# Zeros for the experts' buffer: written to its empty rows after routing instead of to all rows at the start, and register loads moved between output tiles

**Trace summary.** How to read it: one execution, slowest core, us unless ns; L and a number is a source line. 1 busy time by engine, 2 the same in 40 slices (tenths; PEclk the granted TensorE clock), 3 DMA queues, 4 the chain that set the end, 5 groups by cost and what they waited for, 6 DMA issues and landing times.

```text
span 2376.8 us, 43960 instructions; the slowest of 8 cores (2349.0 to 2376.8 us)
## 1 busy us (share of the span) xinstructions
PE 2206.8 (93%) x15525; PEld 1399.9 (59%) x15688; DVE 1065.4 (45%) x2176; ACT 693.1 (29%) x1342; POOL 331.3 (14%) x539
## 2 busy tenths in 40 slices
PE   5998988999999999999999899989979999998977
PEld 4665664566646665556444467857756697683433
DVE  5676756666666665566441221121111211211366
ACT  4443542355515552445221102121111211111000
POOL 1110100112101210121111010111101021011230
PEclk9999999999999999999999999999989999999988
DMA  7999967699839895798799489899999899999998
GB/s 121 200 206 211 192 124 160 196 174 155 148 142 205 154 149 134 191 181 154 143 243 236 122 234 174 162 189 188 234 192 192 156 189 213 188 206 189 235 308 300
DMA packets 110701, 444.99 MB, mean 187 GB/s; under 512 B 12416, under 2 KB 12432, under 8 KB 100368
## 3 DMA queue, kind: packets, MB, share of 16 engines
q0 software_dynamic: 76640, 278.47, 68.8%
q1 hardware_dynamic: 33840, 163.59, 19.6%
HBM read 577.84 MB, written 109.05 MB: 289 GB/s over the span
## 4 chain that ended last, share of the span: by engine, by line
PE 66%; DMA 20%; DVE 7%; issue 4%; ACT 1%; another core or an unknown queue 1%; POOL 0%; DVEq 0%; SPq 0%; ACTq 0%; POOLq 0%
PE ps L781 14%; PE ps L737 11%; PE ps L450 10%; PE ps L463 8%; DMA wr<-w_t 7%; PE ps L748 7%; PE ps L424 6%; PE ps L435 6%; DMA wv<-wv_t 3%; DMA out<-acc 2%; DVE FW L1135 2%; DMA eo<-eos 2%; DMA out<-y 1%; DVE Tt L1188 1%; DMA gg<-eo,idx 1%
## 5 line engine op out<-in xcount | busy, mean ns | idle before, releaser
L781 PE MATMUL ps<-wr,gb 128*128 128x512 bf16 x1124 | 254.2, 386 | 36.9 <-DMA wr<-w_t 35.3
L450 PE MATMUL ps<-wv,xT 128*128 128x256 bf16 x2048 | 246.7, 281 | 29.3 <-DMA wv<-wv_t 19.8
L1623 POOL DMA_DIRECT2D wr<-w_t x240 | 128.3, 548 | 874.6 <-PE ps L748 356.4
L737 PE MATMUL ps<-xg,wr 128*128 128x256 bf16 x2048 | 246.2, 274 | 3.3 <-ACT eos L1095 3.2
L748 PE MATMUL ps<-xg,wr 128*128 128x0 bf16 x2048 | 246.1, 274 | 0.0
L463 PE MATMUL ps<-wo,ob 128*128 128x512 bf16 x996 | 230.5, 386 | 16.1 <-DVE y L1315 11.7
L1075 ACT ACTIVATE sil<-ps 128x256 bf16<-128x256 f32 (+2 forms) x160 | 74.6, 470 | 569.6 <-PE ps L737 426.9
L435 PE MATMUL ps<-xT,wq 128*128 128x512 bf16 x978 | 231.9, 379 | 7.1 <-DVE qt L1200 3.7
L450 PEld LDWEIGHTS ps<-wv,xT 128*128 128x128 bf16 x2048 | 202.2, 101 | 61.5 <-issue 33.2
L424 PE MATMUL ps<-xT,wk 128*128 128x512 bf16 x983 | 224.9, 381 | 4.9 <-DMA wk<-wk_t 2.4
L1465 DVE TENSOR_TENSOR gb<-sil,ps 128x256 bf16<-128x256 bf16 (+1 forms) x128 | 62.4, 488 | 367.1 <-PE ps L737 284.4
(11 more groups left out here) (163 smaller groups left out, 2551.5 us busy)
## 6 DMA issues: line engine op xcount, KB each, us to landing
wr<-w_t POOLq DMA_DIRECT2D x240, 512.0 KB, 32.4
wv<-wv_t POOLq DMA_DIRECT2D x64, 512.0 KB, 7.2
wk<-wk_t POOLq DMA_DIRECT2D x64, 512.0 KB, 12.1
wq<-wq_t POOLq DMA_DIRECT2D x64, 512.0 KB, 10.7
xs<-x2T SPq DMA_DIRECT2D x40, 512.0 KB, 16.0
y1d<-y SPq DMA_DIRECT2D x20, 1024.0 KB, 6.5
xst<-xs SPq DMA_DIRECT2D x40, 512.0 KB, 20.4
eo<-eos SPq DMA_DIRECT2D x40, 512.0 KB, 9.8
```

The lines of the kernel that those rows point to most:

```text
L450: ins = t.matmul(self.ps[:, b, (i % 2) * 256:(i % 2 + 1) * 256], self.x_of(q)[:, k, i * 128:(i + 1) * 128], self.wv[:, k * 256:(k + 1) * 2 ...
L737: ins = t.matmul(self.ps[:, bk, 0:w], self.wr[c % NRING][:, k * 128:(k + 1) * 128], rhs, start=(k == 0), stop=(k == 15))
L781: ins = t.matmul(self.ps[:, bk, :], lhs, self.wr[c % NRING][:, dg * 512:(dg + 1) * 512], start=(ic == 0), stop=(ic == 7))
L1623: p.dma_start(self.wr[c % NRING][:, :], src).then_inc(self.d_wr[c % NRING], 16)
```

**Starting point.**

| what | value |
|---|---|
| time, median of 3 runs | 2380.76 us (2377.09 to 2528.38) |
| profiled execution: its time / span of its slowest core (core 4) | 2378.34 us / 2376.8 us |
| TensorE busy | 2206.8 us, 93% of the span |
| VectorE, ScalarE, GpSimd busy | 45%, 29%, 14% |
| mean busy share of the DMA engines, 120 to 180 us and 180 to 240 us | 1.00 and 0.99, at 204 and 206 GB/s |
| stores of zeros | 40 of 512 KB, issued from 73.8 to 284.3 us, median 16.0 us to landing |
| granted clock of TensorE, 210 to 220, 220 to 230, 230 to 240 us | 1.00, 0.66, 1.00 |
| loads of the first expert's rows issued by SyncE | from 1278.40 us |
| TensorE busy, 1320 to 1340 us | 13.45 us of 20 |

**Computes.**

```python
x = x + attn(layernorm(x))        # gated linear attention, 16 heads of 128, x: (4, 4096, 2048)
# q = silu(x Wq), f = sigmoid(x Wk), log_f = log_sigmoid(f), v = x Wv, chunked scan, rmsnorm, Wo
x = x + ffn(layernorm(x))
# ffn, 16384 tokens in 8 experts, top 2 of a softmax gate:
weights, idx = top_k(softmax(xf @ gate_w.T), 2)
h  = einsum('td,eid->eti', xf, w1)
g  = silu(h) * einsum('td,eid->eti', xf, w3)
eo = einsum('eti,edi->etd', g, w2)
y  = einsum('etd,te->td', eo, comb)               # comb: the two weights of each token
z  = silu(xf @ ws1.T) * (xf @ ws3.T) @ ws2.T      # shared expert
```

**Patch.**

`xs` is no longer cleared in pass 1. Once the counts are known, in the fifth of eight steps of block 0's hidden layer, VectorE zeroes one tile and computes for each expert five lists of 128 row numbers, from the expert's count upwards; a row at or past the expert's end gets a number beyond the buffer, which the DMA skips. GpSimd issues 40 indirect DMAs of zeros, five ahead of each of weight chunks 27 to 34. The loads of the first expert's rows wait for its five, those of the second for the other 35. The 16 register loads of TensorE go, two at a time, behind the eight output tiles of block 0's down projection.

```diff
+        self.zbase = at("zbase", [128, NX, 5], F32, o + 5440)   # also zend, zrow, zidx
-        self.d_zero = sem("d_zero")
+        self.d_zero = [sem("d_zero%d" % i) for i in range(2)]
+        self.v_zero = sem("v_zero")
...
                 t.wait_ge(self.v_flag, 1)
-                count = [t.value_load(self.rows[0:1, e:e + 1]) for e in range(NX)]
+                count, self.cols = [], []
                 one = t.to_reg(1)
-                self.cols = [t.shape_register(e) for e in range(NX)]
-                for e in range(NX):
-                    width = t.value_load(self.wide[0:1, e:e + 1], min_val=NARROW, max_val=CAP - 256)
-                    t.move_shape([self.cols[e]], [[(one, width), (one, one), (one, one), (one, one)]])
             if b < NX:
                 self.pe_xg(t, b)
-            self.pe_down(t, b)
+            for tt in range(4 if 0 < b < NB - 1 else 8):
+                self.pe_down(t, b, tt)
+                if b == 0:
+                    count.append(t.value_load(self.rows[0:1, tt:tt + 1]))
+                    width = t.value_load(self.wide[0:1, tt:tt + 1], min_val=NARROW, max_val=CAP - 256)
+                    self.cols.append(t.shape_register(tt))
+                    t.move_shape([self.cols[tt]], [[(one, width), (one, one), (one, one), (one, one)]])
...
     def act_x2(self, a, n):
-        if n == 0:
-            a.wait_ge(self.d_zero, 16 * (SLOTS // 128))
-        else:
+        if n:
...
+    def dve_empty(self, v):
+        v.wait_ge(self.d_sc[2], 32 * 5)
+        v.memset(self.xn2[2][:, :], 0.0).then_inc(self.v_zero, 1)
+        v.wait_ge(self.p_iota, 4)
+        cb = self.cnt[:, :]
+        cnt = bass.AP(tensor=cb.tensor, offset=cb.offset, ap=[list(cb.ap[0]), [1, NX], [0, 5]])
+        v.tensor_tensor(self.zrow[:, :, :], self.zbase[:, :, :], cnt, OP.add).then_inc(self.v_tmp, 1)
...
+        v.tensor_tensor(self.zend[:, :, :], self.zrow[:, :, :], self.zend[:, :, :],
+                        OP.is_ge).then_inc(self.v_tmp, 1)
...
+        v.scalar_tensor_tensor(self.zidx[:, :, :], self.zend[:, :, :], FAR, self.zrow[:, :, :], OP.mult,
+                               OP.add).then_inc(self.v_zero, 1)
...
-        v.memset(self.x2T[:, :], 0.0).then_inc(self.v_cst, 1)
...
+                if b == 0 and ic == 4:
+                    self.dve_empty(v)
...
     def pool_scatter(self, p, n):
-        if n == 0:
-            p.wait_ge(self.d_zero, 16 * (SLOTS // 128))
...
+    def pool_empty(self, p, e):
+        if e == 0:
+            p.wait_ge(self.v_zero, 2)
+        for j in range(5):
+            p.indirect_dma_start(self.xs[:, :],
+                                 bass.IndirectOffsetOnAxis(self.zidx[:, e, j:j + 1].bitcast(U32), 0),
+                                 self.xn2[2][:, :], None, bounds_check=self.limit,
+                                 oob_is_err=False).then_inc(self.d_zero[min(e, 1)], 16)
...
+            if 27 <= c < 27 + NX:
+                self.pool_empty(p, c - 27)
             self.pool_chunk(p, c)
...
     def sp_xst(self, s, e, j):
+        if e < 2 and j == 0:
+            s.wait_ge(self.d_zero[e], 80 if e == 0 else 560)
...
     def sp_program(self, s):
-        s.wait_ge(self.v_cst, 3)
-        for i in range(SLOTS // 128):
-            if i % 5 == 0:
-                s.wait_ge(self.t_k, 3 * (i // 5) + 4)
-            s.dma_start(self.xs[i * 128:(i + 1) * 128, :], self.x2T[:, :]).then_inc(self.d_zero, 16)
```

More of the change, by code:

```diff
@@ L210, in __init__ @@
         self.wide = at("wide", [128, 8], I32, o + 5408)
+        self.zbase = at("zbase", [128, NX, 5], F32, o + 5440)
+        self.zend = at("zend", [128, NX, 5], F32, o + 5600)
+        self.zrow = at("zrow", [128, NX, 5], F32, o + 5760)
+        self.zidx = at("zidx", [128, NX, 5], I32, o + 5920)
         self.rows = at("rows", [128, 8], I32, o + 5376)
@@ L752, in pe_tail, with pe_down @@
         ins.then_inc(self.t_u3 if wh else self.t_h, 1)
[L754 to L763, removed]
+    def pe_down(self, t, b, tt):
+        if tt == 0:
+            t.wait_ge(self.v_g, HN[b, 7, len(BLOCKS[b][2]) - 1])
+            for ic in range(8):
+                c = 24 * b + 16 + ic
+                t.wait_ge(self.d_wr[c % NRING], 16 * (c // NRING + 1))
+        for dg in range(4):
+            self.pe_y(t, b, tt, dg)
     def pe_y(self, t, b, tt, dg):
@@ L1292, in dve_place @@
             v.reduce_max(self.flag[:, 0:1], self.cnt[:, :], axis=AX.X).then_inc(self.v_flag, 1)
+    def dve_empty(self, v):
[5 more added lines that the diff above has]
+        v.tensor_tensor(self.zrow[:, :, :], self.zbase[:, :, :], cnt, OP.add).then_inc(self.v_tmp, 1)
+        self.nv_tmp += 1
+        v.wait_ge(self.v_tmp, self.nv_tmp)
+        v.tensor_tensor(self.zend[:, :, :], self.zrow[:, :, :], self.zend[:, :, :],
+                        OP.is_ge).then_inc(self.v_tmp, 1)
+        self.nv_tmp += 1
+        v.wait_ge(self.v_tmp, self.nv_tmp)
+        v.scalar_tensor_tensor(self.zidx[:, :, :], self.zend[:, :, :], FAR, self.zrow[:, :, :], OP.mult,
+                               OP.add).then_inc(self.v_zero, 1)
     def dve_left(self, v, q, step):
@@ L1638, in pool_program @@
         self.pool_wk(p, 1)
+        p.iota(self.zbase[:, :, :], [[CAP, NX], [128, 5]], channel_multiplier=1,
+               allow_small_or_imprecise_dtypes=True).then_inc(self.p_iota, 1)
+        p.iota(self.zend[:, :, :], [[CAP, NX], [0, 5]], base=CAP, channel_multiplier=0,
+               allow_small_or_imprecise_dtypes=True).then_inc(self.p_iota, 1)
         p.dma_start(self.nw[:, :], self.nw_t[:, :]).then_inc(self.d_cst, 16)
```

**Estimate beforehand.** TensorE was taken to bound the kernel nearly everywhere, busy for 93% of the span. 2380 - 16 (weight waits) - 2 (clock) - 4 (register loads) + 1 (late row) gave about 2359 us, range 2347 to 2373.

**Outcome.** The edit saved 0.93% of the run time.

The changed kernel takes 2359.46 us, median of 15 runs, against 2382.04 us of 15 runs of the kernel before beside it: a ratio of 0.9907, 95% interval 0.9884 to 0.9930. The forecast was 2359 us. Medians, those of the kernel before included, are over all executions and ratios over the undisturbed ones; an experiment's time without a ratio is its one undisturbed execution.

The account below looks back on a forecast made before the run.

Parts of the forecast that it names:

- two terms that were too small: Pass 1: 15 to 17 us saved on weight waits plus some 2 us of clock; TensorE's register loads: 4 us saved.
- the 17.9 us of waits for wv: Pass 1: TensorE's eight waits for projection weights while zero stores fill the DMA engines; 15 to 17 us saved.
- 2 us for the clock: Pass 1: clock fell to 0.66 of full speed around the wait near 220 us; may give back some 2 us.
- The step that the saving lasts because the rest follows TensorE: After pass 1: the program follows TensorE step by step, so what pass 1 saves should last to the end.
- the old gap of 6.55 us: Ahead of the first expert's transposes: TensorE waits only for register loads; spreading them between output tiles saves 4 us.
- GpSimd's time and the landing of the first expert's rows: Block 0: five indirect DMAs take 6.5 us, forty 52 us; first five land near 1310, rows load until about 1330.
- It allowed 1 us: First expert's rows, loaded just when the hidden layer ends at 1331.65: 1 us added for a late row.
- The route to a slower time that was named: Mostly skipped indirect DMAs run several times longer: first expert's rows 15 us late, accumulators 20 us more; about 2395 us.

**Why the forecast of 2359 us came out right, and its terms did not.**

The measured outcome, 22 us or 0.9%, is the sum of three things. Pass 1 no longer waits for weights behind stores of zeros, which brings every core to the FFN 20 to 29 us earlier. TensorE's register loads have left a gap, which gives 8 us more. And the 40 indirect DMAs of the late zeros hold up TensorE on one die by 14 to 34 us, on whose cores the metric then ends. In the two profiles core 4, on the die without the gaps, begins the first expert 36.7 us earlier than before and ends 31.9 us earlier (2376.8 to 2344.9 us); core 3, on the die with them, begins it 4.6 us later and ends at 2361.4 us. The total was right by luck: two terms that were too small and one that was left out cancelled.

**Pass 1: the mechanism was right, the size too small.** The forecast took 15 to 17 us of the 17.9 us of waits for wv, and 2 us for the clock. The stretch from 60 us to the first matmul of the output projection on core 4, before and after (length, busy us of TensorE, of its weight loads, VectorE, ScalarE, GpSimd; granted clock, DMA share, GB/s):

```profile
60.00:378.18 318.18, 294.47 (x2201) 195.44 (x2218) 214.49 (x449) 150.46 (x301) 37.44 (x71) 0.97 0.95 189
```

```profile
60.00:355.78 295.78, 286.86 (x2205) 192.22 (x2221) 217.16 (x455) 150.08 (x300) 37.44 (x71) 0.99 0.83 135
```

It is 22.4 us shorter. TensorE's idle time fell by 14.8 us (23.7 to 8.9), about what was forecast for the waits; of the 17.9 us of waits for wv 3.6 are left on this core:

```profile
PE ps L455 <- DMA wv<-wv_t: 3.6, 2, 2.1
```

Its busy time for the same matmuls fell by 7.6 us: that is the clock, granted at 0.97 on average before and 0.99 after. Before, the 10 us windows around or just behind the waits of 3.16, 3.18, 3.80 and 3.82 us had a granted clock of 0.83, 0.83, 0.66 and 0.84, and the one behind a wait of 2.45 us had 1.00; after, every such window from 60 to 350 us has 1.00. So four of the waits cost their own time and then a stretch at the lower level, 1.2 GHz. This is the term that was mis-sized: 7.6 us in place of 2. Another 6.4 us came between there and block 0, 4.0 of them busy time and 2.4 idle time; the runs do not show why. That the stores are what costs the time is shown by putting them back: in the profiles of five kernels that have them again block 0 starts at 1204.6 to 1223.3 us, in the three profiles without them at 1185.0 to 1195.8. The step that the saving lasts because the rest follows TensorE held in the main: cores 4 to 7 begin the first expert 31.7 to 36.7 us earlier and end 26.8 to 35.1 us earlier.

**The register loads: right, and too small as well.** The forecast let them cost a part of the old gap of 6.55 us between the output tiles and counted 4 us saved. They cost nothing there: with the spread loads as the only change the hidden layer takes 112.3 us to the first transpose on every core but one (112.5 us) in place of 119.0 to 119.1, the down projection 55.0 to 55.3 us in one piece as before, and the transposes, which had followed the gap, 4.6 to 4.8 us in place of 5.8 to 7.2. That kernel has a ratio of 0.9977 to the kernel before, some 5 us.

**The late zeros: the forecast looked for their cost in the wrong place.** It costed GpSimd's time and the landing of the first expert's rows. Both went as forecast or better: 1.23 to 1.28 us from start to start of one DMA, and the loads of the rows were issued 7.9 us after the first of the five DMAs began (1268.37 to 1276.23 us on core 3), where the forecast had allowed some 17 us. It allowed 1 us. The cost is on TensorE, which depends on none of these DMAs there: on core 3 it was busy for 37.07 us of the 60 us from 1283 to 1343 us, on core 4 for 59.65 us (core 3, then core 4):

```profile
1283.00:1343.00 60.00, 37.07 (x194) 16.20 (x195) 5.77 (x9) 5.60 (x8) 32.62 (x36) 0.81 0.83 191
1283.00:1343.00 60.00, 59.65 (x334) 29.66 (x342) 20.03 (x29) 5.87 (x7) 29.47 (x33) 1.00 0.92 238
```

Waits of TensorE in 1280 to 1345 us on core 3 ("issue" is idle time that nothing in the profile ends):

```profile
PE ps L744 <- issue: 14.3, 13, 2.2
PE ps L787 <- issue: 7.1, 7, 1.4
PE ps L680 <- issue: 1.1, 1, 1.1
```

These 22.5 us, and a granted clock of 0.81 in these 60 us, make most of the 34 us by which the time from block 0's first matmul to the first expert's is longer on core 3 (206.6 us) than on core 4 (172.2 us).

What this hangs on was tried piece by piece. Without the late DMAs there are no such gaps on any core. With 40 of them there are gaps on at least one die, whatever the rows: 4 KB of zeros and skipped rows mixed, all rows skipped, none skipped at 4 bytes, none skipped at 512 bytes. With 16 of them, which still cover every empty row, no core lost more than 2 us, and the profiled execution took 2328.6 us where the changed kernel took 2341.33 us on the same chip. So the train of indirect DMAs is the cause of the loss, and a shorter and sparser one (16 in 43 us, 2,048 rows in place of 5,120) hardly has it; the runs do not separate the number of DMAs, the number of rows and their density. That the loss needs skipped rows, zeros written to HBM or packets of 4 bytes, or comes from the register loads alone, is excluded by these runs.

**The route to a slower time that was named** was indirect DMAs that take several times longer when most of their rows are skipped, with the first expert's rows late. That did not happen: all-skipped DMAs landed 2.1 us after their issue on an unaffected core, and TensorE waited for no row of the first expert. Rows of 4 bytes that were really written did just that, and made the kernel 3.3% slower.

**What stays open** is by what way the DMAs hold TensorE up, and why on one die only. It was cores 0 to 3 in both profiles of the changed kernel and with rows of 512 bytes, and cores 4 to 7 with all rows skipped, run on another chip than the last of these; the chip may decide, and that is untested. A core's own 40 DMAs are not enough: with valid rows of 4 bytes on cores 0 to 3, cores 2 and 3 stopped when cores 4 to 7 wrote such rows too, and hardly stopped when those had all theirs skipped. On the affected die the record loses landings of DMAs too: from 1260 to 1340 us the trace of the changed kernel has 246 records of landings on core 3 and 944 on core 4. The DMA view of the changed kernel has no landing time for the weights of this stretch on core 3 (1260 to 1345 us), and has one on core 4 (1240 to 1310 us):

```profile
wr<-w_t POOLq DMA_DIRECT2D x8, 512.0 KB
```

```profile
wr<-w_t POOLq DMA_DIRECT2D x9, 512.0 KB, 15.5
```

Lost records alone do not make the gaps: with 16 indirect DMAs, 104 to 227 of 11,904 landings are missing on each of cores 0 to 3, which lost no more than 2 us, and in the kernel before 43 to 118 of 12,288 on each of cores 4 to 7.

That the gaps and most of core 3's losses fall in one stretch points to a path which records, semaphores and issue share, and no more than points. The Trainium skill, "NOTIFIC — the notification-queue block", section 7.1 Overflow, says that the block that writes such records pushes back on its producers inside rather than lose a record, and could thereby throttle an engine; here records are lost as well, and no run here is without recording, so neither this nor its share of the time is shown. On core 3, 18 of the 21 gaps come after one to four matmuls. The Trainium skill, "Runtime: NRT & Kernel Launch", section Instruction fetch mechanics, says that instructions are fetched in blocks of 256; a late fetch would then stop TensorE once in a block, and the trace does not agree with that.

**What to carry to other kernels.**

A store that nobody waits for still costs, where it fills the DMA engines ahead of loads that TensorE waits for: count the waits, and then the stretches at a lower clock behind some of them, which here were worth half of the waits again. Look at TensorE on all cores when a long train of indirect DMAs is added, even one that moves hardly a byte and that nothing on TensorE depends on, and cut lists that can hold no valid row: 16 lists cleared here what 40 did. Register loads go behind queued matmuls, not ahead of the first one.

**What the runs showed of the hardware that was not expected.**

A skipped row is not free of a packet. The DMA totals of the page, before and after, have 4,096 more packets under 512 bytes and 16.76 MB less, which is 4,096 rows of 4 KB (12,416 to 16,512, and 444.99 to 428.23 MB):

```profile
DMA packets 110701, 444.99 MB, mean 187 GB/s; under 512 B 12416, under 2 KB 12432, under 8 KB 100368
```

```profile
DMA packets 110701, 428.23 MB, mean 181 GB/s; under 512 B 16512, under 2 KB 16528, under 8 KB 100368
```

In trains of 40 such DMAs, 128 rows of 4 bytes, written to HBM by one indirect DMA, took a median of 52.4 us to land (core 0), rows of 512 bytes 8.5 us (core 4), skipped ones 2.1 us (core 0). While the short ones were under way, from 1285 to 1420 us on core 0, weight chunks took a median of 56.5 us to land at a mean of 76 GB/s.
